# Moving a rotary embedding from VectorE to GpSimd, and rolling expert blocks into each other

## The diff under test

In the first layer GpSimd now does the whole rotation of a tile in `take_projected`: both half products with the sines, the product with the cosines, and the sum, each waiting for the one before it (`link`); the last sets `q_ready` or `k_ready`. `rotate` and its two calls are removed from VectorE, and with it the semaphores `cos_ready` and `sin_ready`.

In the experts the loop over f has 8 turns instead of 11 (12 on ScalarE and VectorE). The last three `down` of block j-1 follow `up(0..2)` of block j; `turn_block` moves to after `up(5)` and taking the turned block to turn 6; the result of block j-1 is taken at turn 3 of block j; the weight splits 4 to 7 of a block move into its own turns 0 to 3. Block 0 and the last two are written out, and the loop runs over the pairs between.

```diff
+TURN_AT, TAKE_AT = 5, 6
             def take_projected(step, t):
                 i = turn_number(step, t) % 2
                 pool.wait_ge(*emptied(X_NUMBER["project", t, step]))
                 if layer(step) == 0:
-                    pool.tensor_tensor(times_cos[:, i, :], projected[:, i, :], cosT[:, :], ALU.mult)\
-                        .then_inc(cos_ready, 1)
+                    link(pool.tensor_tensor(times_sin[0:D1 // 2, i, :], projected[D1 // 2:D1, i, :],
+                                            sinT[D1 // 2:D1, :], ALU.mult))
+                    link(pool.tensor_tensor(times_sin[D1 // 2:D1, i, :], projected[0:D1 // 2, i, :],
+                                            sinT[0:D1 // 2, :], ALU.mult))
+                    link(pool.tensor_tensor(times_cos[:, i, :], projected[:, i, :], cosT[:, :], ALU.mult))
+                    if t < T_K and step:
+                        pool.wait_ge(scores_ready, start_of(step - 1) + (t + 1) * GROUP[0])
+                    if t < T_K:
+                        pool.tensor_tensor(qT[:, t, :], times_cos[:, i, :], times_sin[:, i, :], ALU.add)\
+                            .then_inc(q_ready, 1)
+                        pool.wait_ge(q_ready, QTILES * step + t + 1)
+                    else:
+                        pool.tensor_tensor(kT[:, step % 2, :], times_cos[:, i, :], times_sin[:, i, :], ALU.add)\
+                            .then_inc(k_ready, 1)
+                        pool.wait_ge(k_ready, step + 1)
                     return
...
-                for f in range(FT + DOWN_LAG):
-                    if f < FT:
-                        up(f)
-                    if f == FT - 1 and not last:
+                for f in range(FT):
+                    up(j, par, f)
+                    if f == TURN_AT and not last:
                         turn_block(j + 1, 1 - par)
                     if f >= DOWN_LAG:
-                        down(f - DOWN_LAG)
+                        down(j, par, f - DOWN_LAG)
+                    elif not first:
+                        down(j - 1, 1 - par, f - DOWN_LAG + FT)
...
+                    if f == TAKE_AT and not last:
                         take_block(j + 1, 1 - par)
-                    if f >= SPLIT_LAG and not last:
+                    if f < FT - SPLIT_LAG:
+                        split_high(j, par, f + SPLIT_LAG)
+                    elif not last:
                         split_high(j + 1, 1 - par, f - SPLIT_LAG)
...
-            def rotate(step, t):
-                n = turn_number(step, t)
-                i = n % 2
-                dve.wait_ge(*emptied(X_NUMBER["project", t, step]))
-                dve.tensor_tensor(times_sin[0:D1 // 2, i, :], projected[D1 // 2:D1, i, :],
-                                  sinT[D1 // 2:D1, :], ALU.mult)
-                dve.tensor_tensor(times_sin[D1 // 2:D1, i, :], projected[0:D1 // 2, i, :],
-                                  sinT[0:D1 // 2, :], ALU.mult).then_inc(sin_ready, 1)
...
+                    if f:
+                        low(j, f - 1)
+                    elif stored_before is not None:
+                        low(j - 1, FT - 1)
+                    if f == DOWN_LAG and stored_before is not None:
+                        take_result(j - 1, 1 - par, stored_before)
+                    if f == TAKE_AT and not last:
+                        take_block(j + 1, 1 - par)
```

More of the change, by code:

```diff
@@ L867, in turn_block @@
                 mm.then_inc(block_turned, 1)
[L869 to L901, removed]
@@ L912, in _ @@
             turn_block(0, 0)
[L913 to L916, removed]
+            expert_block(0, 0, first=True)
+            with pe.Fori(0, (BLOCKS - 3) // 2) as pair:
+                for n in range(1, 3):
+                    expert_block(2 * pair + n, n % 2)
+            expert_block(BLOCKS - 2, 1)
+            expert_block(BLOCKS - 1, 0, last=True)
@@ L918, in _ @@
+            for f in range(FT - DOWN_LAG, FT):
+                down(BLOCKS - 1, 0, f)
         @block.scalar
@@ L1070, in split_high, with high @@
                     .then_inc(w13_high_ready, 1)
[L1072 to L1083, removed]
+            def high(j, f):
+                act.wait_ge(product_ready, PRODUCT0 + FT * j + f + 1)
+                act.activation(gated_hi[:, f % N_GATED, :], gated[:, f % N_GATED, :], ACT.Copy)\
+                    .then_inc(gated_high_ready, 1)
@@ new lines, in expert_block @@
+            def expert_block(j, par, first=False, last=False):
+                for f in range(FT):
+                    act.wait_ge(up_ready, FT * j + f + 1)
+                    act.activation(rectified[:, f % N_UP, :], up_bank[f % N_UP][:, 0:SLOTS], ACT.Relu)\
+                        .then_inc(relu_ready, 1)
+                    if f:
+                        high(j, f - 1)
+                    elif not first:
+                        high(j - 1, FT - 1)
+                    if f == TAKE_AT and not last:
@@ L1094, in _ @@
-            expert_block(BLOCKS - 1, 0, True)
+            expert_block(0, 0, first=True)
+            with act.Fori(0, (BLOCKS - 3) // 2) as pair:
+                for n in range(1, 3):
+                    expert_block(2 * pair + n, n % 2)
+            expert_block(BLOCKS - 2, 1)
+            expert_block(BLOCKS - 1, 0, last=True)
+            high(BLOCKS - 1, FT - 1)
             for b in range(B):
@@ L1199, in _ @@
                 take_rows(k, (0, False))
-            for t in FIRST_TILES:
-                rotate(0, t)
             for n in range(LAST_SLOT):
@@ L1212, in _ @@
                         take_values(of, which)
-                    if kind == "project" and which != T_V and layer(of) == 0:
-                        rotate(of, which)
                 for kind, which, of in EVENTS.get(n, []):
@@ new lines, in _ @@
+            for f in range(SPLIT_LAG):
+                if f in DVE_LOW:
+                    split_low(0, 0, f)
+            take_block(0, 0)
+            expert_block(0, 0)
+            with dve.Fori(0, (BLOCKS - 3) // 2) as pair:
+                for n in range(1, 3):
+                    expert_block(2 * pair + n, n % 2, pair)
+            expert_block(BLOCKS - 2, 1, (BLOCKS - 3) // 2)
+            expert_block(BLOCKS - 1, 0, (BLOCKS - 2) // 2, True)
+            low(BLOCKS - 1, FT - 1)
+            take_result(BLOCKS - 1, 0, (BLOCKS - 1) // 2)
```

90 lines of the change are left out of this document (52 added, 38 removed).

## The computation

```python
def _rope(t):
    t1, t2 = jnp.split(t, 2, axis=-1)
    rot = jnp.concatenate([-t2, t1], axis=-1)
    return t * cos + rot * sin
q = _rope((h @ q_project.T + q_bias).reshape(B, S, Hq, D).transpose(0, 2, 1, 3))
k = _rope((h @ k_project.T + k_bias).reshape(B, S, Hkv, D).transpose(0, 2, 1, 3))
scores = jnp.einsum('bgrqd,bgkd->bgrqk', qg, k) * scale        # causal softmax, times v, o_project
# second layer: plain attention; then
probs = softmax(t @ gate_w); topw, topi = top_k(probs, 2)      # weights normalised
up = einsum('th,ehf->etf', t, w1)
gated = relu(up) * einsum('th,ehf->etf', t, w3)
out = einsum('eth,te->th', einsum('etf,efh->eth', gated, w2), combine)
```

## Baseline

| | us |
|---|---|
| median of 3 runs (lowest, highest) | 2118.68 (2111.32, 2121.69) |
| the profiled execution, its own time | 2119.49 |
| its span, first to last instruction | 2117.6 |
| busy: TensorE, VectorE, ScalarE, GpSimd | 1850.3, 1563.4, 1300.5, 1231.4 |
| mean granted TensorE clock | 0.954 |

### One profiled run, no edit

The page is one execution under the profiler, slowest core; times in us unless marked ns, Lnnn a source line. Parts: engine busy times, 40 slices in busy tenths (PEclk is TensorE's granted clock), DMA queues, the critical chain, the costliest instruction groups (busy, mean ns, idle before and its releaser), DMA issues.

```text
span 2117.6 us, 38294 instructions
## 1 busy us (share of the span) xinstructions
PE 1850.3 (87%) x12142; PEld 1470.9 (69%) x12142; DVE 1563.4 (74%) x3685; ACT 1300.5 (61%) x3728; POOL 1231.4 (58%) x1299
## 2 busy tenths in 40 slices
PE   5899899989998999999999999999832999999980
PEld 3666676667766767666766666776632999999980
DVE  6888878887887688778778887778551777777756
ACT  3556555655655677777777777777512667666650
POOL 5534533543454887678767876676016655565645
PEclk9999999999999999999999999999955999999995
DMA  5001100110001100000000000000015455555523
GB/s 219 26 26 35 42 26 26 35 41 26 26 26 41 36 26 26 26 26 26 26 26 26 26 26 26 26 26 11 11 53 213 151 203 208 208 193 188 188 78 111
DMA packets 83269, 147.38 MB, mean 70 GB/s; under 512 B 4656, under 2 KB 60464, under 8 KB 82736
## 3 DMA queue, kind: packets, MB, share of 16 engines
q1 hardware_dynamic: 80048, 137.14, 19.1%
q0 software_dynamic: 3072, 8.39, 1.2%
HBM read 127.16 MB, written 18.35 MB: 69 GB/s over the span
## 4 chain that ended last, share of the span: by engine, by line
PE 64%; DVE 15%; ACT 8%; issue 7%; POOL 6%; DMA 0%; ACTq 0%; POOLq 0%; DVEq 0%
PE bank L766 7%; PE bank L776 7%; PE bank L791 7%; PE bank L881 4%; PE bank L883 4%; PE bank L882 4%; PE bank L806 3%; PE bank L807 3%; PE bank L808 3%; PE bank L786 3%; DVE times_sin L1147 2%; PE bank L727 2%; PE bank L728 2%; PE bank L729 2%; PE bank L762 2%
## 5 line engine op out<-in xcount | busy, mean ns | idle before, releaser
L985 ACT ACTIVATE probs<-bank,negmax 128x128 f32<-128x128 f32 (+3 forms) x768 | 413.6, 539 | 289.1 <-DVE negmax L1160 286.8
L1172 DVE TENSOR_SCALAR probs<-probs,rinv 128x128 f32<-128x128 f32 (+3 forms) x768 | 458.6, 597 | 0.1
L996 ACT ACTIVATE probsT<-bank 128x128 f32<-128x128 f32 (+3 forms) x768 | 341.6, 445 | 172.0 <-PE bank L776 170.3
L1160 DVE TENSOR_REDUCE negmax<-bank 128x1 f32<-128x128 f32 (+3 forms) x768 | 363.3, 473 | 102.8 <-PE bank L768 101.3
L776 PE MATMUL bank<-identity,probs 128*128 128x128 f32 x1920 | 342.5, 277 | 23.5 <-ACT probsT L996 14.9
L593 POOL TENSOR_TENSOR times_cos<-projected,cosT 128x512 f32<-128x512 f32 x80 | 121.0, 1513 | 275.9 <-ACT projected L962 275.9
L776 PEld LDWEIGHTS bank<-identity,probs 128*128 128x128 f32 x1920 | 207.4, 141 | 77.3 <-issue 40.2
L881 PE MATMUL bank<-slot_hi,w_hi 128*128 128x256 f32 x736 | 211.1, 287 | 2.0 <-DVE slot_lo L1330 2.0
L883 PE MATMUL bank<-slot_hi,w_lo 128*128 128x256 f32 x736 | 209.3, 284 | 0.0
L882 PE MATMUL bank<-slot_lo,w_hi 128*128 128x256 f32 x736 | 209.3, 284 | 0.0
L579 POOL TENSOR_TENSOR w_lo<-w_qkv,w_hi 128x256 fp32r<-128x256 f32 x192 | 167.3, 871 | 58.2 <-ACT w_hi L930 47.8
(11 more groups left out here) (184 smaller groups left out, 5167.1 us busy)
## 6 DMA issues: line engine op xcount, KB each, us to landing
w_even<-w_in_dram SPq DMA_DIRECT2D x36, 1024.0 KB, 7.1
w_odd<-w_in_dram SPq DMA_DIRECT2D x33, 1024.0 KB, 7.1
w_qkv<-wa_in_dram SPq DMA_DIRECT2D x16, 768.0 KB, 4.4
w_qkv<-wb_in_dram SPq DMA_DIRECT2D x16, 768.0 KB, 4.4
w_o<-oa_in_dram SPq DMA_DIRECT2D x16, 512.0 KB, 3.7
w_o<-ob_in_dram SPq DMA_DIRECT2D x16, 512.0 KB, 3.8
slot_tok<-slot_rows SPq DMA_DIRECT2D x23, 256.0 KB, 9.6
slot_results<-result SPq DMA_DIRECT2D x23, 256.0 KB, 2.2
```

What stands on the lines that cost most here:

```text
L985: act.activation(probs[:, i, 0:w], score_bank[unit % N_SCORE][:, 0:w], ACT.Exp, bias=negmax[:, i:i + 1], accum_out=rowsum[:, i:i + 1]).the ...
L996: act.activation(probsT[:, j % 2, i, 0:q + 1, q * P:(q + 1) * P], turn_bank[unit % N_TURN][:, 0:(q + 1) * P].rearrange("p (k n) -> p k n", ...
L1160: dve.tensor_reduce(negmax[:, i:i + 1], score_bank[unit % N_SCORE][:, 0:(Q_ORDER[unit % QT] + 1) * P], AX_X, ALU.max, negate=True).then_in ...
L1172: dve.tensor_scalar(probs[:, i, 0:w], probs[:, i, 0:w], rinv[:, i:i + 1], None, ALU.mult)\
```

## Forecast, written ahead of the run

VectorE's rotation, delaying oT_lo and so TensorE, was taken to bound the first layer. Gains of 31 us there and 13 in the experts: 2119.49 - 31 - 13 = about 2075, 2074 from the median; range 2040 to 2112.

## On the chip

The kernel now needs 1.6% less time.

The changed kernel takes 2084.43 us (median of 4 runs, 2080.55 to 2086.51) beside 2119.41 of the kernel before on the same chip: a ratio of 0.984, with a 95% interval of 0.9809 to 0.987. The forecast was 2074, in a range of 2040 to 2112. The direction held and the time lies 10 us above the forecast. The total is close because larger errors cancel.

What follows compares the result with a forecast made beforehand.

Steps and rivals of the forecast that it cites:

- What bounds the kernel before: First layer: TensorE and VectorE take turns being late, rotation delaying oT_lo; fourteen steps take 599.1 us, 42.8 each.
- The wait at `turn_v` (L748): First layer: 10.4 us wait of TensorE stays, since VectorE only waits for ScalarE there; 0.7 us a step.
- GpSimd's prices: First layer: rotation instructions cost 1.308 us each, weight splits 0.747 and 0.736, as in the second layer.
- The rival with contended prices: First layer: GpSimd's rotation instructions stay near 1.506 us, deciding from about 1.45; 17 us slower, 2136; chance 0.13.
- The ordinary step: First layer, steps turning no rows: 37.66 busy + 0.7 + 0.6 = 39.0 us; steps with rows 40.6.
- waits not visible yet: First layer: 0.6 us added to each ordinary step for further TensorE waits; bounds 0 and 1.8.
- The charge for backlog: First layer: GpSimd lateness costs 2.5 us after each of four normalisations (10 us) and 6 us at the start.
- A margin: First layer: w_qkv weights land at 14.7 us of a step, before ScalarE wants them at 17.1.
- one of the prediction's own signs: First layer: prediction is wrong if ScalarE waits for q_ready, k_ready or weights in every step.
- The experts: Expert stage: rolled blocks remove the gated_lo wait, 22 joints x 0.6 = 13 us gained; bounds 0 and 18.
- GpSimd sets the pace: First layer: waiting for releases makes GpSimd 41.5 us a step, leaving 12 us gain there; 2094; chance 0.22.
- Both floors are reached: First-layer steps at 37.7 and 39.3 without charges, 18 us from the experts; 2036; chance 0.08.

Runs made afterwards that it cites:

- experiment 7: Changed kernel plus one useless cosine product per first-layer step on GpSimd (the dose of one product, keys' tile): 2100.94 us, ratio 0.9909.
- experiment 5: Changed kernel with the final sum of the first layer's rotation moved to VectorE, three products kept on GpSimd: 2042.01 us, ratio 0.963.
- experiment 6: Changed kernel with the first layer's wo_lo subtractions moved to VectorE, the whole rotation kept on GpSimd: 2055.6 us, ratio 0.9698.
- experiment 8: Changed kernel plus one useless cosine product on GpSimd for each of the five tiles of a first-layer step: 2171.45 us, ratio 1.0242.
- experiment 3: Changed kernel with two buffers for the attention weights w_qkv, so loads start a step earlier: 2079.33 us, ratio 0.9815.
- Experiment 11: Changed kernel with the rotation's final sum on VectorE and the first four rotations' half products there too: 2033.97 us, ratio 0.9599.
- experiment 9: The kernel of experiment 5 plus one useless cosine product per first-layer step on GpSimd, keys' tile: 2054.35 us, ratio 0.9695.
- experiment 10: Changed kernel with both the rotation's final sum and the first layer's wo_lo subtractions on VectorE: 2043.45 us, ratio 0.9642.

## Review

### Why the prediction was right, and where it was off

**What bounds the kernel before** was read rightly for `output`: VectorE's rotation in front of `oT_lo`. With it gone, those waits are gone. Two parts of the reading failed. The wait at `turn_v` (L748), which the prediction put down to ScalarE alone and kept in its sum, all but goes (0.8 of 10.4 us); and at `turn_rows`, where it was to go, 10.0 of 16.3 stay. The prediction left out that the rotation makes ScalarE late as well, through the maximum for which ScalarE waits; in the first layer of before and of after:

```profile
ACT probs L985 <- DVE negmax L1160: 216.0, 132, 4.8
```

```profile
ACT probs L1002 <- DVE negmax L1169: 45.1, 57, 2.0
```

ScalarE's copy that `oT_lo` waits for ahead of `turn_v` starts 8.9 us into an ordinary step of before and 7.6 into one of after. That the earlier maximum is what brings it forward is argued from these rows; no run takes it alone.

**GpSimd's prices** held: 1.28 to 1.30 against 1.308, 0.75 and 0.73 against 0.747 and 0.736. The rival with contended prices (1.45 or more) is out.

**The ordinary step** was forecast at 39.0 and came out at 37.3; rows steps (2, 6 and 10) at 40.6 came out at 39.4 to 40.4. The 0.6 for "waits not visible yet" and the 0.7 for L748 do not show. The 39.28 for a rows step was misread: its window in the earlier trace rows, 158.00 to 200.30, lies over step 3 (159.02 to 199.47), which turns no rows, and holds 217 matmuls only because it is wider than the step. TensorE is busy 38.87 us in step 2 of before and 38.45 in step 6 of after, so little hangs on it. Taken as ten steps of 37.34 and four of 39.45 (the mean of steps 6 and 10), steps 1 to 14 would take 531.2 us, 67.9 below the 599.1 of before.

**The charge for backlog is the step that failed.** I put 2.5 us on each of four normalisations and 6 on the start, 16 in all. The fourteen steps took 572.2 us, 41.0 above that base: 12.0 in step 1, 6.2 and 7.5 in steps 5 and 9, 6.5 in 12 and 13, 7.8 in step 14 (which was 47.2 us long before, too), and about 1 in the rows steps. The mistake is in the slack. I took 3 us of idle time from a step of 39 and GpSimd's 36.0; but the same change that I expected to shorten the step also takes that slack away. What is left of it, 1.6 us, is the wait ahead of tile 2, where the queue as I wrote it down has its 3 us (31.0 to 34.1), and experiment 7 shows that a dose doesn't fill it. With 37.3 of work and waits in a step of 37.3, a normalisation of 6.8 us is paid for almost in full: step 5 is 6.2 longer. I charged 2.5. Experiments 5 and 6 on one side, 7 and 8 on the other show that it is GpSimd's work that is paid for.

**A margin failed too, and with it one of the prediction's own signs came in.** It would be wrong, it said, if ScalarE waited for weights in every step. ScalarE did: the 14 waits for `w_qkv` stand one in each of steps 0 to 13, 4.7 to 8.0 us in steps 0, 1, 5, 9 and 13 and 1.6 to 2.7 in the others, where 2.4 us to spare were reckoned (14.7 against 17.1). In step 7 the load is issued at 337.48 and ends ScalarE's wait at 341.80, after 2.2 us. In such a step this costs nothing: TensorE has no wait in step 7, and with the waits for weights gone (experiment 3) ordinary steps still take 37.3 to 37.5.

**What the sum left out.** It covered steps 1 to 14. Ahead of step 1 after lost 4.0 us more (step 1 starts at 78.17 instead of 74.16, ScalarE's copies), and from step 15's copy to the second layer's first scores another 4.6 (41.6 instead of 37.0); there TensorE waits 4.2 us for `wo_lo` (1.7 in before). 67.9 - 41.0 - 4.0 - 4.6 = 18.3, where 31 was forecast.

**The experts** were under-sized: 18.9 us, where 13 was forecast and 18 was the upper bound. No wait for `gated_lo` is left, and matmuls follow at 0.12 us through the joint, as these lines of TensorE at `down` (L905 to L909) behind `up` (L891 to L893) show:

```profile
1672.59 0.28 PE L892 MATMUL bank<-slot_lo,w_hi 128*128 128x256 f32 x1
1672.71 0.28 PE L893 MATMUL bank<-slot_hi,w_lo 128*128 128x256 f32 x1
1672.83 0.28 PE L905 MATMUL bank<-w_hi,gated_hi 128*128 128x256 f32 x1
1672.95 0.28 PE L907 MATMUL bank<-w_lo,gated_hi 128*128 128x256 f32 x1
1673.07 0.28 PE L909 MATMUL bank<-w_hi,gated_lo 128*128 128x256 f32 x1
```

18.9/22 = 0.86 us a joint, where I took 0.6 and bounded it with 0.83. The term was mis-sized because it kept the wait at the block's start: besides the 0.58 the 0.10 there went too, and the 0.07 by which the second matmul behind each of these two waits came late in before (0.19 instead of 0.12), in all 0.82. The moved loads cost nothing, as reckoned: TensorE's one wait in the experts of after is 1.8 us at their start, for `slot_lo`.

**The second layer** was put at no change and is 4.1 us longer in the profiled run of after. In the profiles of all thirteen kernels, none of which changes that stretch, it takes 916.0 to 922.7 us. So the 4.1 is within what the stretch varies by, and nothing shows the change to be its cause.

**The rivals.** "GpSimd sets the pace" was given 0.22 and a time of 2094; the measured 2084 lies midway between it and the forecast, and its mechanism holds, though not in its form: GpSimd sets the pace not by late releases in every step but after a normalisation, at the start and at the end. "Both floors are reached", with 0.08, was right about the ordinary steps and the experts and wrong about the absence of charges. Experiment 11 comes to 2034, close to that rival's 2036, once GpSimd is relieved, though steps 1 and 14 still take 44.3 and 43.4 there.

**Two rules and the trace.** The Trainium skill, "GPSIMD Engine Reference", section "Engine selection", prefers VectorE for two-input elementwise work. Of the three splits that ran, the one with one instruction of the four on VectorE and three on GpSimd is the best (2042 us, with four on GpSimd 2084, with one on GpSimd and the experts rolled 2104): it has most of them on GpSimd, against the rule, and the last on VectorE, as the rule says. All four on VectorE, or two, weren't tried. The sum, the same in shape on both engines, costs 0.92 us into `qT` and 0.69 into `kT` on VectorE (experiment 5), 1.29 and 1.31 on GpSimd (after): 1.4 to 1.9 times as much, where the prediction set 1.308 against 0.68, the price of `oT_lo`, which has one input in a bank. The Trainium skill, "SBUF — State Buffer", section "SBUF: two separate sides", calls the shared port a lock that the loser waits for. The trace doesn't show the lock, but whose instructions lengthen: VectorE's normalisation of 512 columns, in the stretch from 160 to 640 us, of before and after:

```profile
L1172 DVE TENSOR_SCALAR probs<-probs,rinv 128x512 f32<-128x512 f32 x45 | 22.3, 496 | 0.0
```

```profile
L1181 DVE TENSOR_SCALAR probs<-probs,rinv 128x512 f32<-128x512 f32 x48 | 42.4, 883 | 0.0
```

It goes from 496 to 883 ns, while GpSimd's instructions stay at 1.29 us. Not every width does: those of 384 columns take 863 ns in before and 740 in after. All normalisations of probabilities in the first layer together take 126.0 us in before and 182.6 in after. VectorE's busy time fell by 164 us, not by the 246.6 of its rotation. VectorE had room for it (387 of 660 us), and no wait of TensorE above names a normalisation.

### What to carry to other kernels

When work is moved to an engine, reckon its slack against the step as it will be once the bottleneck is shorter, not as it is now; count the gaps between its instructions, and don't count as slack a wait whose releaser stands behind that same engine. Where a queue is filled to the step's length, work that comes only now and then (here a normalisation every few steps) is paid for almost in full each time (6.2 of 6.8 us), and moving off the engine about as much per step as the largest such piece takes recovers it: one of the four instructions, 1.4 us five times a step, gave back 42 us. Room has a place as well as a size: 5.5 us of idle time late in a step did not hide 1.4 us of work ahead of it (experiment 9). To tell a bound from a symptom, add a dose of useless work to the suspected engine, and take some away in two different ways; a second buffer for whatever the waits name tells whether that wait is a cause.

### What was not expected of the hardware

The price of the same instruction depends on what the other engine does: GpSimd's split of 128 by 256 costs 0.73 to 0.75 us while VectorE has no part in the rotation, 0.90 to 0.98 when VectorE does five sums a step, and in before, with VectorE's half products too, 0.97 to 0.99. VectorE's sum of 512 columns into `qT` costs 0.89 to 1.07 us as a mean where VectorE makes it in every step, into `kT` 0.69 (1.26 in experiment 10), while its `oT_lo`, with one input in a bank, stays at 0.68 to 0.69 in every kernel.

The granted clock is lower in steps with long waits of TensorE: 1.00 in step 7 of after, which has none, 0.96 in step 5 (the longest wait 3.5 us) and 0.90 in step 1 (78.17 to 127.51, one of 7.9); 0.99 over the whole first layer of experiment 11 and 0.96 over that of after. Not every wait goes with a lower clock: step 7 of the dose of one, with its wait of 1.2, stays at 1.00. Such a step costs time beyond its waits: in step 5 TensorE's 209 matmuls take 38.92 us, in step 7 the same number 37.34.
